# A four-layer graph network on one core: six buffer sets in the first pass, layer 1's target ids gathered before layer 1, its scatter through six buffers of its own, and layer 3's first gathers ahead of one wait

## The diff under test

Four things change. The first pass rotates over six buffer sets, the two new ones in `gat` and `eca`. The target ids of layer 1 get a place for every tile, in `idxo`, which is free after the first pass; the ids of the first five rounds are gathered right behind the first pass's gathers, before layer 0's messages, and those of the other rounds stay where they were, one round ahead. The kept rows of layer 1 are loaded and scattered chunk by chunk through six buffers in `eca` instead of three in `ot`; the first six loads wait for the stores of all rounds but the last, and the scatters for the gathers of layer 1. In layer 3, GpSimd's wait for the dense stores (`do_sem`) moves behind the first four rounds' gathers; SyncE's own wait for them stays where it is.

```diff
-SETS = 4
+SETS = 6
+DFIRST = 5
-        dli = sb("dli", [P, W, 4], I32)
+        dli = idxo[:, 0, :]
+        def end_rows(i, g):
+            k = i % SETS
+            if k < 4:
+                return sc[k][:, g, :].rearrange("p (t k) -> p t k", t=4)
+            return (gat, eca)[k - 4][:, g, :, 0:P]
+        s_dl_first = sem("s_l1_dst_first")
+        KB = 2 * W
+        kept_in = [sem(f"s_kept_in{b}") for b in range(KB)]
+        kept_out = [sem(f"s_kept_out{b}") for b in range(KB)]
+        kept = [eca[:, b % W, :, b // W * TW:(b // W + 1) * TW] for b in range(KB)]
+        EDGE_CHUNKS = [c for c in range(NCH) if 4 * c < NTV]
...
 # SyncE
-            def kept_rows_in(i):
-                for g in G:
-                    again(hold, L1.sca[g], 64, i)
-                    sp.dma_start(ot[:, g, :, :], rows_of(H1, i, g)).then_inc(L1.sst[g], 16)
+            def kept_rows_in(c):
+                b = c % KB
+                if c >= KB:
+                    sp.wait_ge(kept_out[b], 64 * (c // KB))
+                sp.dma_start(kept[b], rows_at(H1, c)).then_inc(kept_in[b], 16)
...
             over_rounds(sp, l1, ROUNDS - 1)
+            for g in G:
+                sp.wait_ge(h1_sem[g], 16 * (ROUNDS - 1))
+            for c in EDGE_CHUNKS[:KB]:
+                kept_rows_in(c)
             l1_out(ROUNDS - 1)
-            for g in G:
-                sp.wait_ge(h1_sem[g], 16 * ROUNDS)
-            over_rounds(sp, kept_rows_in, ROUNDS - 1)
...
+            for c in EDGE_CHUNKS[KB:]:
+                if c == W * (ROUNDS - 1):
+                    for g in G:
+                        sp.wait_ge(h1_sem[g], 16 * ROUNDS)
+                kept_rows_in(c)
...
 # GpSimd
             for i in range(ROUNDS):
                 if i == FIRST // W:
                     pool.wait_ge(s_idxo, 64)
                 edge_ends(i)
             pool.wait_ge(s_idx, 8)
+            for i in range(DFIRST):
+                dst_rows(i)
             for g in G:
                 pool.wait_ge(mm_sem[g], 16 * ROUNDS)
             messages(0)
...
-                    pool.wait_ge(dl_sem[g], 64 * (i + 1))
+                    if i >= DFIRST:
+                        pool.wait_ge(dl_sem[g], 64 * (i + 1 - DFIRST))
                     for t in range(4):
-                        gather_all(gat[:, g, t, TW:2 * TW], T, dli[:, g, t:t + 1].bitcast(U32), L1.gat[g])
+                        gather_all(gat[:, g, t, TW:2 * TW], T, dli[:, 4 * c + t:4 * c + t + 1].bitcast(U32), L1.gat[g])
...
-            dst_rows(0)
+            pool.wait_ge(s_dl_first, 64 * W * DFIRST)
             for i in range(ROUNDS):
                 gathers1(i)
-                if i + 1 < ROUNDS:
+                if DFIRST <= i + 1 < ROUNDS:
                     dst_rows(i + 1)
-            for i in range(ROUNDS):
-                kept_rows_out(i)
             for g in G:
-                pool.wait_ge(L1.sca[g], 64 * rounds_of(g))
+                pool.wait_ge(L1.gat[g], 128 * rounds_of(g))
+            for c in EDGE_CHUNKS:
+                kept_rows_out(c)
+            for b in range(KB):
+                pool.wait_ge(kept_out[b], kept_total(b))
...
-            for g in DG:
-                pool.wait_ge(do_sem[g], 16 * DROUNDS)
...
             for i in range(4):
                 gathers3(i)
+            for g in DG:
+                pool.wait_ge(do_sem[g], 16 * DROUNDS)
             for r in range(N3 + 1):
```

More of the change, by code:

```diff
@@ L382, in gnn_kernel, with kept_total @@
                   ("pack", "z", "negm", "lrelu", "carry", "ex", "lnden", "rden", "norm", "out"),
-                  ("flag", "e", ("mrun", "mseg", "dcar"), "d", "val", ("carry", "den", "num"), "dmax", "att", "v2"))
+                  ("flag", "e", ("mrun", "mseg", "dcar"), "d", "val", ("carry", "den", "num"), "dmax", "att", "v2"), ("mk", "gat"))
         dl_sem = par_sems("s_l1_dst")
+        s_dl_first = sem("s_l1_dst_first")
         h1_sem = par_sems("s_l1_h1")
         s_l1_c = sem("s_l1_c")
+        KB = 2 * W
[3 more added lines that the diff above has]
+        EDGE_CHUNKS = [c for c in range(NCH) if 4 * c < NTV]
+        def kept_total(b):
+            return 64 * len([c for c in EDGE_CHUNKS if c % KB == b])
         L2 = Pass("l2", ("z", "norm", "center", "var", "h", "out"),
@@ L696, in _, with rows_at @@
                 sp.wait_ge(L0.dve.sem, L0.dve.at(ROUNDS - 1, "agg", g))
-            def kept_rows_in(i):
-                for g in G:
-                    again(hold, L1.sca[g], 64, i)
-                    sp.dma_start(ot[:, g, :, :], rows_of(H1, i, g)).then_inc(L1.sst[g], 16)
+            def rows_at(table, c):
+                return table[bass.ds(c * P, P), :].rearrange("p (t k) -> p t k", t=4)
+            def kept_rows_in(c):
[3 more added lines that the diff above has]
+                sp.dma_start(kept[b], rows_at(H1, c)).then_inc(kept_in[b], 16)
             def l1_in(i):
@@ L722, in _ @@
             over_rounds(sp, l1, ROUNDS - 1)
+            for g in G:
+                sp.wait_ge(h1_sem[g], 16 * (ROUNDS - 1))
+            for c in EDGE_CHUNKS[:KB]:
+                kept_rows_in(c)
             l1_out(ROUNDS - 1)
-            for g in G:
-                sp.wait_ge(h1_sem[g], 16 * ROUNDS)
-            over_rounds(sp, kept_rows_in, ROUNDS - 1)
[L728 to L733, removed]
+            for c in EDGE_CHUNKS[KB:]:
[4 more added lines that the diff above has]
+            for b in range(KB):
+                sp.wait_ge(kept_out[b], kept_total(b))
             def dense_in(i, pair):
@@ L744, in dense_out @@
                     sp.dma_start(dense_rows(i, g, out), do[g][0:DP, :, :]).then_inc(do_sem[g], 16)
-            def rows_at(table, c):
-                return table[bass.ds(c * P, P), :].rearrange("p (t k) -> p t k", t=4)
             def l2_in(i):
@@ L891, in edge_ends @@
                     for t in range(4):
-                        rows = sc[i % SETS][:, g, t * P:(t + 1) * P]
+                        rows = end_rows(i, g)[:, t, :]
                         gather_all(rows[:, 0:C], x, idxo[:, 0, 4 * c + t:4 * c + t + 1].bitcast(U32), la_gat[i % SETS * W + g])
@@ L914, in rows_new, with dst_rows @@
                         scatter(T, idx[:, I_DSTH, 4 * c + t:4 * c + t + 1], ot[:, g, t, :], L0.sca[g])
+            def dst_rows(i):
+                for g in G:
+                    c = W * i + g
+                    if not real(i, g):
+                        continue
+                    for t in range(4):
+                        gather_all(dli[:, 4 * c + t:4 * c + t + 1], dst_r, idx[:, I_PERMS, 4 * c + t:4 * c + t + 1],
+                                   s_dl_first if i < DFIRST else dl_sem[g])
             pool.wait_ge(s_idxo_first, 32)
@@ L932, in _ @@
                 pool.wait_ge(L0.sca[g], 64 * rounds_of(g))
[L934 to L942, removed]
             def gathers1(i):
@@ L953, in gathers1, with kept_rows_out @@
                         gather_all(gat[:, g, t, 0:TW], T, idx[:, I_SRCC, 4 * c + t:4 * c + t + 1], L1.gat[g])
-                    pool.wait_ge(dl_sem[g], 64 * (i + 1))
+                    if i >= DFIRST:
+                        pool.wait_ge(dl_sem[g], 64 * (i + 1 - DFIRST))
                     for t in range(4):
-                        gather_all(gat[:, g, t, TW:2 * TW], T, dli[:, g, t:t + 1].bitcast(U32), L1.gat[g])
[L958 to L965, removed]
-            dst_rows(0)
+                        gather_all(gat[:, g, t, TW:2 * TW], T, dli[:, 4 * c + t:4 * c + t + 1].bitcast(U32), L1.gat[g])
+            def kept_rows_out(c):
+                b = c % KB
+                pool.wait_ge(kept_in[b], 16 * (c // KB + 1))
+                for t in range(4):
+                    scatter(T, idx[:, I_SRCH, 4 * c + t:4 * c + t + 1], kept[b][:, t, :], kept_out[b])
+            pool.wait_ge(s_dl_first, 64 * W * DFIRST)
             for i in range(ROUNDS):
                 gathers1(i)
-                if i + 1 < ROUNDS:
+                if DFIRST <= i + 1 < ROUNDS:
                     dst_rows(i + 1)
-            for i in range(ROUNDS):
-                kept_rows_out(i)
             for g in G:
-                pool.wait_ge(L1.sca[g], 64 * rounds_of(g))
+                pool.wait_ge(L1.gat[g], 128 * rounds_of(g))
+            for c in EDGE_CHUNKS:
+                kept_rows_out(c)
+            for b in range(KB):
+                pool.wait_ge(kept_out[b], kept_total(b))
             def index(row, c, t):
@@ L1550, in tail @@
                     rows_norm(i + 1, PAIR_A)
-            for k in G:
-                dve.wait_ge(L1.sca[k], 64 * rounds_of(k))
+            for b in range(KB):
+                dve.wait_ge(kept_out[b], kept_total(b))
             rows_mean(0, PAIR_A)
@@ L1730, in la @@
                     pe.wait_ge(L.act.sem, L.act.at(i - 1, "sabs", g))
-                    turn(ps[g][0], [sc[i % SETS][:, g, blk[t]] for t in range(4)], L.pe.done("z"))
+                    turn(ps[g][0], [end_rows(i, g)[:, t, :] for t in range(4)], L.pe.done("z"))
                 for g in G:
```

(10 more changed lines are left out.)

## The computation

```python
x = LN(x + relu(x + segsum(sigmoid(z @ Wf) * softplus(z @ Ws), dst)))   # L0: z = [x[dst], x[src], edge_attr]
x = LN(x + out1)       # L1: attention over edges; rows of x at row=src and col=dst
                       #     e = leaky(src_score[row] + dst_score[col]); softmax within a segment of equal row
                       #     out1 = segsum(xp[col] * alpha, row)
x = LN(x + relu((x - gcn_agg(x, src, dst)) @ W2.T + b2))                 # L2
x = LN(x + gru(x, post(mean, min, max, std of h over dst)))              # L3
```

## The kernel as it stood

| | us |
|---|---|
| median of 3 runs | 4887.01 (4885.97 to 4890.14) |
| profiled execution | 4883.07, span 4881.3 |
| PE busy | 2654.9 (54%) |
| GpSimd (POOL) busy | 2661.4 (55%) |
| VectorE (DVE) busy | 2587.0 (53%) |
| ScalarE (ACT) busy | 2273.5 (47%) |

### Its profile

One profiled execution on the slowest core, in us unless ns is written; L12 is line 12 of the kernel. 1 busy time (PEld: TensorE's weight loads), 2 busy tenths in 40 slices (PEclk: granted clock), 3 DMA queues, 4 the chain that ended last, 5 costly groups with the idle time before them and its releaser, 6 DMA issues.

```text
span 4881.3 us, 43804 instructions
## 1 busy us (share of the span) xinstructions
PE 2654.9 (54%) x7624; PEld 1210.1 (25%) x7624; DVE 2587.0 (53%) x3979; ACT 2273.5 (47%) x4060; POOL 2661.4 (55%) x2573
## 2 busy tenths in 40 slices
PE   0344444445322222200477787877887775877777
PEld 0222221112110111100133333333333332332232
DVE  7677773333346465520255656655565652655554
ACT  0245552222232222300377777777777773655554
POOL 7568826777677777557522222222221206777775
PEclk9866665555555555555699999999999996988887
DMA  4244532222111121111222222222222113433331
GB/s 67 83 149 172 174 145 81 64 64 59 37 43 43 40 47 35 45 42 50 58 57 57 62 63 57 59 65 54 59 63 61 54 43 91 124 96 98 102 101 52
DMA packets 316598, 355.60 MB, mean 73 GB/s; under 512 B 179795, under 2 KB 203032, under 8 KB 316374
## 3 DMA queue, kind: packets, MB, share of 16 engines
q1 hardware_dynamic: 216130, 275.77, 18.4%
q0 software_dynamic: 81536, 78.21, 7.6%
q10 hardware_dynamic: 18836, 0.60, 0.3%
HBM read 254.59 MB, written 107.03 MB: 74 GB/s over the span
## 4 chain that ended last, share of the span: by engine, by line
PE 30%; POOL 23%; issue 17%; DVE 16%; ACT 9%; DMA 4%; ACTq 1%; DVEq 1%; SPq 0%; POOLq 0%
PE ps L1697 24%; POOL T L878 5%; POOL gat L869 4%; POOL out L878 3%; POOL d1x L873 3%; POOL d1x L869 3%; POOL eca L869 3%; ACT ksign L2069 3%; DVE sc L1052 3%; PE ps L1715 3%; DVE ksign L1040 2%; PE ps L1947 2%; POOL dli L869 1%; DVE d1s L1096 1%; DVE d1s L1067 1%
## 5 line engine op out<-in xcount | busy, mean ns | idle before, releaser
L869 POOL DMA_INDIRECT gat<-T,idx x588 | 588.1, 1000 | 1238.5 <-PE ps L1897 1059.7
L869 POOL DMA_INDIRECT sc<-in_x,idxo x392 | 460.0, 1173 | 181.9 <-issue 113.7
L878 POOL DMA_INDIRECT T<-ot,idx x392 | 396.1, 1010 | 194.0 <-issue 113.3
L1697 PE MATMUL ps<-ksign,mats 128*128 128x512 f32 (+1 forms) x636 | 414.9, 751 | 141.8 <-DVE ksign L1049 98.6
L1721 PE MATMUL ps<-mats,ksign 64*128 64x64 f32 (+1 forms) x540 | 85.9, 305 | 735.8 <-DVE ksign L1040 735.8
L1040 DVE TENSOR_TENSOR ksign<-ps,ksign 128x512 f32<-128x512 f32 (+1 forms) x208 | 141.8, 688 | 609.3 <-ACT ksign L2069 608.1
L2069 ACT ACTIVATE ksign<-ps 128x512 f32<-128x512 f32 (+1 forms) x301 | 179.5, 597 | 513.0 <-PE ps L1697 277.2
L1715 PE MATMUL ps<-mats,pk 128*128 128x128 f32 x536 | 117.8, 381 | 523.2 <-DVE pk L1040 273.5
L869 POOL DMA_INDIRECT d1x<-X,idx x196 | 203.4, 1038 | 179.6 <-DMA d1x<-H 120.1
L869 POOL DMA_INDIRECT eca<-M,idx x196 | 188.5, 962 | 146.1 <-DMA M<-dn 79.7
L1721 PEld LDWEIGHTS ps<-mats,ksign 64*128 64x128 f32 (+1 forms) x540 | 63.5, 185 | 821.1 <-issue 617.1
(11 more groups left out here) (447 smaller groups left out, 7257.0 us busy)
## 6 DMA issues: line engine op xcount, KB each, us to landing
mk<-MK SPq DMA_DIRECT2D x152, 256.0 KB, 3.5
T<-d1o SPq DMA_DIRECT2D x32, 805.7 KB
dn<-T SPq DMA_DIRECT2D x100, 257.8 KB
d1x<-in_x SPq DMA_DIRECT2D x32, 781.2 KB
out<-sc SPq DMA_DIRECT2D x100, 250.0 KB
M<-dn SPq DMA_DIRECT2D x51, 266.0 KB, 10.2
sc<-EAT SPq DMA_DIRECT2D x25, 512.0 KB
d1r<-RW SPq DMA_DIRECT2D x25, 512.0 KB, 3.9
```

What stands on the lines that cost most here:

```text
L869: pool.indirect_dma_start(out=dest, out_offset=None, in_=table, in_offset=bass.IndirectOffsetOnAxis(ap=index, axis=0)).then_inc(done, 16)
L878: pool.indirect_dma_start(out=table, out_offset=bass.IndirectOffsetOnAxis(ap=index, axis=0), in_=source, in_offset=None, bounds_check=node ...
L1697: m = pe.matmul(dest, lhsT, rhs, start=(k == 0), stop=(k == len(parts) - 1))
```

## Timing with the edit

New time over old: 0.982, so faster.

The median went from 4888.58 us to 4800.07 us (4 runs of each), 88.5 us less; the ratio is 0.982 with a 95% interval of 0.9802 to 0.9838. The prediction was 4795 us, within 4770 to 4830. The profiled execution after has a span of 4793.4 us, 87.9 us less than before, and the busy time of every engine is within 13 us of what it was: what went is waiting.

A forecast was written before the change was run, and what follows sets the result against it. It took VectorE and ScalarE to bound the first pass, and GpSimd's issue, then the compute chain, layer 1. Savings of 16 + 42 + 35 = 93 us gave 4794 us; predicted 4795 us, range 4770 to 4830.

The forecast's parts named there:

- the round-0 ids: Ahead of layer 1's round 0: twelve id gathers stood alone on the path; 12 x 1.36 = 16 us saved.
- the ids of rounds 1 to 4: Layer 1: four rounds issue 24 gathers instead of 36, compute chain takes over; each gives 10.5 us, together 42 us.
- the wait for the last round's kept rows: Layer 1's scatter: first six chunks need only the stores of the round before; about 35 us of 61.5 us saved.
- The two extra buffer sets: First pass, paced by VectorE and ScalarE: the sets only move GpSimd's idle time about and take nothing off the path.
- The 60 early ids: Before layer 0's messages: 60 of 196 id gathers, 81 us, go into GpSimd's idle stretch and should be hidden.
- the floor of 37 us: Layer 1's compute chain: from packing to the last store of the last round some 37 us, limiting rounds without ids.
- 49 chunks that follow: Layer 1's scatter behind its first six chunks: bound by GpSimd's issue either way.
- Layer 3's moved wait: Layer 3's first gather still waits for rows SyncE loads after all dense stores; 120.1 us stay, 0 us gained.

## Review

### Why the prediction was right

The cause of the 88.5 us of gain is that three pieces of GpSimd's time and waiting left the path around layer 1: the round-0 ids (about 14 us by the trace), the ids of rounds 1 to 4 (47 us) and the wait for the last round's kept rows (35 us). With the ids of rounds 1 to 4 put back in layer 1 the kernel lost 47.6 us of its 88.5 us gain, and with all loads of kept rows put back behind the last round's stores it lost 34.7 us. What is left, 6.2 us, agrees with what the round-0 ids saved less the 7 us by which the scatter and the last stage got longer, but it is smaller than the times resolve, and no run put the round-0 ids back alone.

The forecast had these three terms as 16, 42 and 35 us, 93 in all. They measured 13.7, 46.9 and 34.6 us, 95.2 in all, and the 7 us that were not forecast brought that down to 88. So the mechanism was right in the main, and that the sum came out within 5 us is in part luck: one term was 5 us short, and this made up for most of what was left out.

Point by point:

- The two extra buffer sets were said to take nothing off the path, and only to move idle time to where the ids can use it. That held. With four sets the messages started at 746.96 us instead of 732.16, because the 60 ids ran past the end of the first pass, and layer 1 started 6.5 us later; the pass itself was no slower. The sets are worth something only through the ids.
- The 60 early ids were to fit into GpSimd's idle stretch before layer 0's messages. They did, and left 59.6 us of it: the first pass's last gather ended at 578.19 us instead of 651.67, and the ids followed. They took 94.0 us instead of the 81 that were forecast from the mean of the ids in layer 1.
- The twelve ids ahead of round 0 were put at 16 us. They had taken 15.0 us before (1268.47 to 1283.51). The first row gather came 13.7 us earlier, since layer 0 ended 0.7 us later and the wait for the table's last scatter was 4.1 instead of 3.4 us.
- The rounds 1 to 4 were put at 10.5 us each, 42 in all, and not at the 16 us that GpSimd's twelve ids of a round take, because the compute chain would take over. The gathers of layer 1 took 46.9 us less. The starts of the rounds' first gathers show where the forecast was 5 us short: from round 0 to 1 they are 30.0 us apart instead of 46.2, the full 16 us, as no compute stands ahead of GpSimd there yet; the next three intervals are 38.2, 37.5 and 36.9 us against 48.1, 47.8 and 47.8. So the floor of 37 us was right and the first of the four intervals was not under it.
- The scatter was said to start 35 us sooner, since the first six chunks need only the stores of the round before. Its wait fell from 61.5 to 26.9 us, 34.6 us. That the number of buffers had no part in it was shown by six buffers with late loads, which waited 62.6 us.
- Once begun, the scatter was said to be bound by GpSimd's issue either way. Nearly: it took 253.4 us instead of 249.9, and with the early loads but only three buffers it stood for 16.9 us behind its third chunk. (The forecast's "49 chunks that follow" are all there are; 43 follow the first six.)
- Layer 3's moved wait was put at 0 us, and its first gather waited 123.2 us, as before 120.1. The reason given, SyncE's own wait for the dense stores, was only part of it. Both SyncE and GpSimd also wait for layer 2's stores ahead of layer 3, and the change left these waits where they were. SyncE's queue in the kernel before shows that they end no sooner:

```profile
4003.69 31.48 SPq L744 DMA_DIRECT2D out<-sc  x4
...
4039.34 0.72 SPq L761 DMA_DIRECT2D X<-ot  x1
4042.80 3.99 SPq L790 DMA_DIRECT2D d1x<-H  x6
```

The dense stores were all issued by 4035.17 us and layer 2's last store of `XH` only by 4040.06 us; the rows for layer 3 were loaded 2.7 us behind that. By this order a kernel without the wait for dense stores would have stood for layer 2's stores until the same time. That kernel wasn't run.

How the rounds of layer 1 run in the changed kernel can be seen in its timeline (start us, us, engine, line, and the idle time before with what ended it):

```profile
1299.88 0.94 POOL L888 DMA_INDIRECT gat<-T,idx  x1 [0.30 <-issue]
...
1373.42 0.63 ACT L2088 ACTIVATE pk<-gat 128x512 f32<-128x512 f32 x1
...
1375.55 0.94 POOL L888 DMA_INDIRECT gat<-T,idx  x1 [5.21 <-ACT pk L2088]
...
1410.40 0.63 ACT L2088 ACTIVATE pk<-gat 128x512 f32<-128x512 f32 x1
...
1412.45 0.95 POOL L888 DMA_INDIRECT gat<-T,idx  x1 [5.12 <-ACT pk L2088]
```

The first line is where round 1's gathers begin, 30.0 us after those of round 0 and without a wait. Then ScalarE begins to pack a round every 37.0 us, and packing waits for nothing; it is GpSimd that waits 5 us a round for the buffer. In the rounds with ids the same pair stands 47.8 us apart and GpSimd never waits. The gain per round is the difference of the two, 10.8 us, and not the 12 x 1.36 us of issue that were taken out. With the ids of all 17 rounds taken out, each further round gained about 10 us, 111.3 us in all, but the ids that no longer fitted into the idle stretch delayed layer 0's messages from 732 to 863 us, and the kernel gained only 65.6 us.

The change stops short of what fits. It left 59.6 us of the idle stretch, and in the kernel with all ids ahead those of eight rounds had ended by 727.84 us, before the messages could start. Three more rounds at 10 to 10.8 us each would gain 30 to 32 us more, by an estimate from these traces; a kernel with eight rounds ahead was not run.

The first six loads wait for more than they need, too: their chunks are of rounds 0 and 1, and they wait for the stores of round 15. But the seventh load stands behind the last round's stores, which SyncE issued at 2042.23 us, and the six chunks lasted until 2046 us. So by this trace an earlier start of the scatter would only have moved the wait behind the sixth chunk, unless there were more buffers or the loads came through another queue. No run tried that.

The same instruction had two prices. GpSimd's id gathers within the first pass of the changed kernel, from 570 to 680 us (count, busy us and mean ns, idle before):

```profile
L888 POOL DMA_INDIRECT idxo<-in_dst,idx x60 | 76.1, 1268 | 18.3 <-issue 18.3
```

They took 1268 ns on average beside a VectorE that was busy for 60 of 80 us there; behind the first pass, in the kernel with all ids ahead, the last 83 took 0.94 us each. The Trainium skill, GPSIMD Engine Reference, section Specifications, says that GpSimd's ways into SBUF are shared with VectorE and contended by VectorE's instructions with two SBUF inputs, among others. The two prices agree with that; no run here parts this contention from the fuller DMA queues of the first pass (a DMA share of 0.45 at 570 to 650 us).

### What to carry to other kernels

Work taken off a saturated issuer gains only down to the next limit, so read the period of the chain behind it from a round whose inputs were all there, and look at the first round apart, where that chain isn't running yet. Idle time of an issuer ahead of a barrier is a budget in microseconds: moved work is free as far as it fits there, priced at what it costs in that place, and nearly every microsecond beyond comes back on the next stage (130.6 us there delayed the stage after it by 123.2). Where a stage reloads what it has stored, don't let the first loads wait for the last stores, and keep enough buffers to cross the one point where a store that still waits for compute stands in the same queue.

### What the runs showed that was not expected

- An id gather, the same instruction with the same sizes, took 0.94 us behind the first pass and 1.27 us on average within it, some of them 2.4 us.
- The last stage took 827.5 to 837.8 us in seven kernels, of which six differ in nothing that this stage runs. So a difference of 5 to 8 us between two of these kernels must be read at the seam where the edit acts and not at the end.
